# Window attention with the padding keys of its edge windows folded into three keys, and both edges of a head slot in one group

## What was changed

The real edge places are dealt anew: the corners of images 0 and 1 go to the right edge, those of images 2 and 3 to the low one, so each edge has 120 queries and 120 real keys. The padding keys of a window share q·k and v and differ in the relative term alone, a sum over rows and columns that splits into a product of exponentials. For each query the kernel now computes the logarithm of the summed exponentials of each of three blocks of padding and puts it into three rows of the relative queries; three keys stand for the blocks, 123 keys in all. One group holds both edges of a slot, one key tile each. The loop has 15 groups a layer where it had 18, and the three edge groups stand between full windows of slot 1. The stages of the padding run on GpSimd, VectorE and ScalarE in the order of `ROW_STEPS`.

```diff
-EDGE_QUERIES = (RIGHT, LOW)
-CORNER_PADS = EDGE * (WIN - EDGE)
-EDGE_KEYS = (RIGHT + WIN * (WIN - EDGE), LOW + CORNER_PADS + (WIN - EDGE) * WIN)
-CODED = 128 + CORNER_PADS
+MAX_ROW, PAD_ROW, ONE_ROW = 2 * WIN, 2 * WIN + 1, GROUP - 1
+SIDE_REAL = IMAGES * WIN * EDGE
+CORNER = EDGE * EDGE
+EDGE_REAL = SIDE_REAL + 2 * CORNER
+PADS = 3
+EDGE_KEYS = EDGE_REAL + PADS
+WINDOWS = IMAGES + 2
+PAD_BLOCKS = SLOTS * 2 * 4
...
+    right = [(b, r, w) for b in range(IMAGES) for r in range(SIDE if b < 2 else WIN) for w in range(WIN, SIDE)]
+    low = [(b, r, w) for b in range(IMAGES) for r in range(WIN, SIDE) for w in range(WIN if b < 2 else SIDE)]
...
+
+    out = np.zeros((GROUP, 2, EDGE_KEYS), np.float32)
+    out[MAX_ROW] = 1.0
+    for e, real in enumerate(_edge_places()):
+        for at, (b, r, w) in enumerate(real):
+            out[r % WIN, e, at] = out[WIN + w % WIN, e, at] = 4.0
+    for n in range(PADS):
+        out[PAD_ROW + n, :, EDGE_REAL + n] = 1.0
+    return np.tile(out, (4, 1, 1))
...
-RIGHT_WIN, LOW_WIN = IMAGES, IMAGES + 1
-GROUPS = [(slot, b) for slot in range(2) for b in range(IMAGES)]
-GROUPS += [(slot, b) for slot in range(SLOTS) for b in (RIGHT_WIN, LOW_WIN)]
+EDGES = IMAGES
+GROUPS = [(0, b) for b in range(IMAGES)] + [(1, 0), (1, 1), (0, EDGES), (1, 2), (1, EDGES), (1, 3), (2, EDGES)]
 GROUPS += [(SLOTS - 1, b) for b in range(IMAGES)]
...
+ROW_STEPS = dict(right_copied=1, low_copied=1, turned=1, largest=2, shifted=2, raised=1, summed=2, logged=1, scaled=1, filled=PADS, back=1)
...
+                def edge(slot):
+
+                    kind = slot % 2
+                    for e in range(2):
+                        codes = in_pieces(c["query_codes"][:, kind, e], e)
+                        for to, of, code in zip(in_pieces(m.edgeQ[:, slot, e], e), pieces(m.q[:, slot], e), codes):
+                            pool.tensor_tensor(to, of, code, ALU.add)
                     if slot == 2:
                         pool.wait_ge(s.k_moved, 16 * 4)
-                    pool.tensor_scalar(as_window(m.edgeK[:, slot, e], e), window(m.k[:, slot // 2], e),
-                                       c["slot_cols"][:, SLOTS + slot:SLOTS + slot + 1], None, ALU.mult).then_inc(s.edge_inputs, 1)
+                    for e in range(2):
+                        for to, of in zip(in_pieces(m.edgeK[:, slot, e], e), pieces(m.k[:, slot // 2], e)):
+                            pool.tensor_scalar(to, of, c["slot_cols"][:, SLOTS + slot:SLOTS + slot + 1], None, ALU.mult)
                     bias = wl["vecs"][:, 13 + slot:14 + slot]
-                    pool.tensor_scalar(m.edgeK[:, slot, e, real:CODED], c["key_codes"][:, kind, e, real:CODED], bias, None, ALU.add)
-                    pool.tensor_copy(m.edgeK[:, slot, e, CODED:], bias.broadcast_to([128, 3 * 128 - CODED]))
-                    pool.wait_ge(s.edge_inputs, edge_masked(n))
-                    pool.tensor_tensor(m.edgeK[:, slot, e, 0:real], m.edgeK[:, slot, e, 0:real], c["key_codes"][:, kind, e, 0:real], ALU.add)\
-                        .then_inc(s.edge_inputs, 1)
+                    pool.tensor_copy(m.edgeK[:, slot, :, EDGE_REAL:], bias.unsqueeze(2).broadcast_to([128, 2, PADS])).then_inc(s.edge_inputs, 1)
+                    pool.wait_ge(s.edge_inputs, edge_masked(slot))
+                    pool.tensor_tensor(m.edgeK[:, slot], m.edgeK[:, slot], c["key_codes"][:, kind], ALU.add).then_inc(s.edge_inputs, 1)
+
+                def shift_pads():
+
+                    pool.wait_ge(edge_rows, edge_row(l, "largest"))
+                    rel = m.edgeT[:, :, 0:2 * WIN].rearrange("k n (d i) -> k n d i", d=2)
+                    for part, at in enumerate((slice(0, EDGE), slice(EDGE, WIN))):
+                        least = m.padmax[:, :, :, part].unsqueeze(3).broadcast_to([128, PAD_BLOCKS, 2, at.stop - at.start])
+                        pool.tensor_tensor(m.padexp[:, :, :, at], rel[:, :, :, at], least, ALU.subtract).then_inc(edge_rows, 1)
+
+                def pad_rows():
+
+                    pool.wait_ge(edge_rows, edge_row(l, "scaled"))
+                    for n, (part_h, part_w) in enumerate(((0, 1), (1, 0), (1, 1))):
+                        pool.tensor_tensor(m.edgeT[:, :, PAD_ROW + n], m.padlog[:, :, 0, part_h], m.padlog[:, :, 1, part_w], ALU.add).then_inc(edge_rows, 1)
...
                 edge(0)
+                shift_pads()
                 edge(1)
+                pad_rows()
                 for n in range(N_GROUPS):
                     divide(n)
-                    if n + 2 < len(EDGES):
-                        edge(n + 2)
-                    elif n + 2 < len(EDGES) + IMAGES:
-                        b = n + 2 - len(EDGES)
+                    if n == 1:
+                        edge(2)
...
-                            e, keys = b - IMAGES, EDGE_KEYS[b - IMAGES]
-                            o = m.bank[j][0:queries(b), 0:keys]
-                            asking = queries_of(slot, b, j)[with_rel]
-                            asked = c["edge_keys"][row(j), e, 0:keys] if with_rel else m.edgeK[row(j), slot, e, 0:keys]
+                            e = step // 2
+                            o = m.bank[j][0:EDGE_REAL, EDGE_KEYS * e:EDGE_KEYS * (e + 1)]
+                            asking = queries_of(slot, b, j, e)[with_rel]
+                            asked = keys_of(slot, b, j, e)[with_rel]
...
-                        last = mm(m.bank[4 + j][:, cols * tile:cols * (tile + 1)], keys_of(slot, b, j, tile)[with_rel],
-                                  queries_of(slot, b, j)[with_rel], start=not with_rel, stop=bool(with_rel))
-                        if step == last_step:
+                        last = mm(m.bank[4 + j][key_rows(b), cols * tile:cols * (tile + 1)], keys_of(slot, b, j, tile)[with_rel],
+                                  queries_of(slot, b, j, tile)[with_rel], start=not with_rel, stop=bool(with_rel))
...
-                for tile in range(tiles):
+                for tile in range(2):
+                    out_at = slice(0, cols) if b < EDGES else slice(cols * tile, cols * (tile + 1))
                     for j in range(4):
-                        last = mm(m.bank[weighed_in(n)][row(j), 0:cols], values_of(slot, b, j, tile), m.probsT[:, n % P_RING, j, cols * tile:cols * (tile + 1)],
-                                  start=tile == 0, stop=tile == tiles - 1)
-                        if tile == tiles - 1:
+                        last = mm(m.bank[weighed_in(n)][row(j), out_at], values_of(slot, b, j, tile),
+                                  m.probsT[key_rows(b), n % P_RING, j, cols * tile:cols * (tile + 1)],
+                                  start=b == EDGES or tile == 0, stop=b == EDGES or tile == 1)
...
+                    if n == 0:
+                        act.wait_ge(edge_rows, edge_row(l, "shifted"))
+                        run(m.padexp[:], m.padexp[:], ACT.Exp, scale=4.0).then_inc(edge_rows, 1)
+                    elif n == 1:
+                        act.wait_ge(edge_rows, edge_row(l, "summed"))
+                        run(m.padlog[:], m.padsum[:], ACT.Ln).then_inc(edge_rows, 1)
...
+                def turn_rows():
+
+                    dve.wait_ge(edge_rows, edge_row(l, "low_copied"))
+                    dve.transpose(m.edgeT[:].rearrange("k n c -> k (n c)"), m.edgeR[:].rearrange("k s e q -> k (s e q)")).then_inc(edge_rows, 1)
+
+                def take_pad_max():
+
+                    dve.wait_ge(edge_rows, edge_row(l, "turned"))
+                    rel = m.edgeT[:, :, 0:2 * WIN].rearrange("k n (d i) -> k n d i", d=2)
+                    for part, at in enumerate((slice(0, EDGE), slice(EDGE, WIN))):
+                        dve.tensor_reduce(m.padmax[:, :, :, part], rel[:, :, :, at], AX, ALU.max).then_inc(edge_rows, 1)
+
+                def sum_pads():
+
+                    dve.wait_ge(edge_rows, edge_row(l, "raised"))
+                    for part, at in enumerate((slice(0, EDGE), slice(EDGE, WIN))):
+                        dve.tensor_reduce(m.padsum[:, :, :, part], m.padexp[:, :, :, at], AX, ALU.add).then_inc(edge_rows, 1)
+
+                def log_pads():
+
+                    dve.wait_ge(edge_rows, edge_row(l, "logged"))
+                    dve.scalar_tensor_tensor(m.padlog[:], m.padmax[:], 4.0, m.padlog[:], ALU.mult, ALU.add).then_inc(edge_rows, 1)
+
+                def turn_rows_back():
+
+                    dve.wait_ge(edge_rows, edge_row(l, "filled"))
+                    dve.transpose(m.edgeR[:].rearrange("k s e q -> k (s e q)"), m.edgeT[:].rearrange("k n c -> k (n c)")).then_inc(edge_rows, 1)
...
+                turn_rows()
                 take_max(2 * FIRST)
+                take_pad_max()
                 for n in range(N_GROUPS):
+                    if n == 1:
+                        sum_pads()
+                    elif n == 2:
+                        log_pads()
+                    elif n == 3:
+                        turn_rows_back()
```

(125 more changed lines are left out.)

100 lines of the change are left out of this document (49 added, 51 removed).

## What the kernel has to compute

```python
xp = jnp.pad(xn, ((0, 0), (0, pad_h), (0, pad_w), (0, 0)))   # 16x16 -> 28x28, windows of 14x14
xw = xp.reshape(B, nh, WS, nw, WS, C).transpose(0, 1, 3, 2, 4, 5).reshape(B * nh * nw, WS * WS, C)
qkv = (xw @ qkv_w + qkv_b).reshape(Bw, N, 3, NH, HD).transpose(2, 0, 3, 1, 4)   # 12 heads of 16
attn = jnp.einsum('bhnd,bhmd->bhnm', q * scale, k)
attn = attn.reshape(Bw, NH, WS, WS, WS, WS) + rel_h[..., :, None] + rel_w[..., None, :]
attn = jax.nn.softmax(attn.reshape(Bw, NH, N, N), axis=-1)
out = jnp.einsum('bhnm,bhmd->bhnd', attn, v)
x = shortcut + (out @ proj_w + proj_b, cut back to 16x16)
```

## Where the time went without the edit

| | before |
|---|---|
| time, median of 3 runs | 350.39 us (349.31 to 350.5) |
| span of the profiled execution | 348.5 us |
| PE, matmuls | 337.8 us busy (97%), 4462 records |
| PEld, weight loads | 256.6 us (74%) |
| DVE (VectorE) | 201.2 us (58%) |
| ACT (ScalarE) | 150.2 us (43%) |
| POOL (GpSimd) | 99.1 us (28%) |
| chain of waits that ended last | PE 89%, DVE 7% |

### Its profile

The page is one execution under the profiler, slowest core; times in us unless marked ns, Lnnn a source line. Parts: engine busy times, 40 slices in busy tenths (PEclk is TensorE's granted clock), DMA queues, the critical chain, the costliest instruction groups (busy, mean ns, idle before and its releaser), DMA issues.

```text
span 348.5 us, 10554 instructions
## 1 busy us (share of the span) xinstructions
PE 337.8 (97%) x4462; PEld 256.6 (74%) x4462; DVE 201.2 (58%) x479; ACT 150.2 (43%) x334; POOL 99.1 (28%) x186
## 2 busy tenths in 40 slices
PE   5999999999998999999999999999999899999997
PEld 3467788889976538977946778878987653998566
DVE  5646668777767500136773667877686750136482
ACT  3474155555556532024257315555556652202330
POOL 4000508985312039200000050998531204000000
PEclk9899999999999999999999999999999999999999
DMA  7972000000002003020021000000000000000002
GB/s 222 392 266 61 3 11 15 10 5 4 3 13 116 23 0 115 0 68 2 0 92 33 26 3 13 12 9 4 5 5 4 2 0 2 0 2 0 2 0 90
DMA packets 10304, 14.22 MB, mean 41 GB/s; under 512 B 3537, under 2 KB 7985, under 8 KB 10258
## 3 DMA queue, kind: packets, MB, share of 16 engines
q1 hardware_dynamic: 9634, 13.47, 12.1%
q10 hardware_dynamic: 624, 0.09, 0.2%
HBM read 11.30 MB, written 0.79 MB: 35 GB/s over the span
## 4 chain that ended last, share of the span: by engine, by line
PE 89%; DVE 7%; issue 1%; ACT 1%; DMA 1%; DVEq 0%
PE banks L965 18%; PE banks L937 12%; PE banks L1058 9%; PE banks L1076 9%; PE banks L984 7%; PE banks L894 6%; PE banks L857 5%; PE banks L828 2%; PE banks L1242 2%; PE banks L1089 2%; PE banks L817 2%; PE banks L1136 2%; PE banks L870 2%; PE banks L1106 1%; PE banks L1163 1%; PE banks L1189 1%
## 5 line engine op out<-in xcount | busy, mean ns | idle before, releaser
L1328 ACT ACTIVATE arena<-banks 128x392 f32<-128x392 f32 (+2 forms) x144 | 62.5, 486 | 50.3 <-PE banks L965 50.3
L937 PE MATMUL banks<-attention_arena 32*128 32x196 f32 x384 | 49.3, 356 | 0.9 <-DVE negmax L1505 0.4
L1508 DVE TENSOR_REDUCE negmax<-banks 128x4 f32<-128x784 f32 x40 | 39.0, 975 | 15.5 <-PE banks L937 15.3
L965 PE MATMUL banks<-attention_arena 32*128 32x196 f32 x384 | 47.2, 341 | 0.4 <-ACT arena L1328 0.4
L965 PE MATMUL banks<-attention_arena,keys 32*128 32x196 f32 x384 | 44.3, 323 | 0.0
L937 PE MATMUL banks<-keys,attention_arena 32*128 32x196 f32 x384 | 43.9, 323 | 0.0
L965 PEld LDWEIGHTS banks<-attention_arena 32*128 32x128 f32 x384 | 30.2, 183 | 6.6 <-issue 4.8
L1058 PE MATMUL banks<-yT,fc 128*128 128x512 f32 (+1 forms) x96 | 33.3, 607 | 0.0
L1076 PEld LDWEIGHTS banks<-fc,arena 128*128 128x128 f32 x192 | 31.1, 190 | 1.5 <-ACT arena L1342 1.5
L965 PEld LDWEIGHTS banks<-attention_arena,keys 32*128 32x128 f32 x384 | 32.1, 184 | 0.0
L1076 PE MATMUL banks<-fc,arena 128*128 128x192 f32 x192 | 31.7, 327 | 0.0
(11 more groups left out here) (172 smaller groups left out, 655.8 us busy)
## 6 DMA issues: line engine op xcount, KB each, us to landing
fc<-in_fc SPq DMA_DIRECT2D x2, 768.0 KB, 5.4
fc<-in_fc SPq DMA_DIRECT2D x2, 576.0 KB, 5.4
attention_arena<-negmaxT SPq DMA_DIRECT2D x68, 1.0 KB
rel<-in_rel SPq DMA_DIRECT2D x2, 448.0 KB, 5.5
x_tok<-in_x SPq DMA_DIRECT2D x4, 192.0 KB, 4.2
inverse<-in_inverse SPq DMA_DIRECT2D x1, 768.0 KB
edge_rel<-negmaxT SPq DMA_DIRECT2D x48, 0.5 KB
inverse<-in_space_back SPq DMA_DIRECT2D x1, 768.0 KB, 4.9
```

The costliest lines, as they stand in the source:

```text
L937: ins = mm(o, asking, asked, start=not with_rel, stop=bool(with_rel))
L965: last = mm(m.bank[4 + j][:, cols * tile:cols * (tile + 1)], keys_of(slot, b, j, tile)[with_rel], queries_of(slot, b, j)[with_rel], start= ...
L1328: run(m.probsT[:, n % P_RING, j, 0:cols], m.bank[4 + j][:, 0:cols], ACT.Exp).then_inc(s.probs, 1)
L1508: dve.tensor_reduce(at[:, 4 * part:4 * part + 4].rearrange("k (j a) -> k j a", a=2), m.banks[:, 2 * part:2 * part + 2, 0:2 * MAIN_KEYS].re ...
```

## Measured

Faster: a run takes 4.1% less time than it did.

In a first series the changed kernel took 336.09 us (334.29 to 365.16, 4 runs) against 349.85 (349.01 to 350.5), a ratio of 0.9591 with a 95% interval of 0.9541 to 0.9641.

A forecast was written before the change was run, and what follows sets the result against it. The prediction took TensorE, through its matmul records, to bound the attention loop. From 350.4 us it took 22.8 for fewer edge-group records and added 4 for the padding chain: about 331.5 us, range 325 to 339.

The forecast's parts named there:

- TensorE bounds the loop, so what counts are its records: Attention loop: TensorE is busy 12.00 of 12.00 us (inner groups) and 19.97 of 20.00 (edge groups), so matmul records count, not waits.
- Three edge groups at 41 to 44 ns a record, 9.8 to 10.6 us a layer, save 22.8 us in all: Edge groups of the attention loop: 240 records a layer replace 528, taking about 11.4 us from each layer, 22.8 in all.
- The chain gives back 4 us: Padding-folding chain on VectorE, ScalarE and GpSimd: costs 1.5 to 3 us a layer, 4 us in all; table loads only perhaps.
- Most of it fits in idle time: Chain's work in the inner window: VectorE busy 8.81, GpSimd 6.24 of 12.00 us, so most fits; first turn and maxima excepted.
- the chain could hold up the first groups for over 11 us a layer: First groups on VectorE, ScalarE and GpSimd: in-order queues lose the whole gain, kernel takes 353 us; chance of slower 0.03.

## Looking back

### Why the forecast held in direction and fell short in size

The main cause of the outcome is that TensorE has fewer matmuls to do. TensorE was busy for practically all of the attention loop before, and the change takes 576 of its 4462 records (a float32 matmul stands as two) away by doing three edge groups a layer where there were six. With the whole chain that folds the padding left out, the two attention loops took 99.6 us against 122.3 before, a gross gain of 22.6 us. It is TensorE's work that shrank and not its waiting: of the profiled span it was idle for 10.7 us before (348.5 less 337.8 busy) and for 10.9 in that run (327.1 less 316.2). Folding the padding then gives back 7.7 us in the loops (107.3 us), 6.8 us by the times, and 14.6 us remain (334.4 us against 349.0 on the same chip). The forecast was 22.8 us gross, 4 given back and about 18.9 net.

- *TensorE bounds the loop, so what counts are its records.* Right as against their columns. With half the columns in the scores of the edge groups the changed kernel took 335.5 us, a ratio of 0.958 to the kernel before, as the changed kernel itself; with the first scores of the old edge groups cut from 280 or 320 columns to 128 the old kernel took 350.52 us against 350.54 (its loops 121.6 us against 122.3). At the price that inner groups would suggest, 5.5 and 8 us of columns were taken out. But the groups fell along with the records, from 18 to 15 a layer, and no run took away one without the other. A group has two pauses of TensorE's starts in both kernels, some 0.30 us ahead of the weighing of its values and 0.26 behind it (62.36 to 62.66 and 59.50 to 59.76 us before, 72.90 to 73.21 and 70.05 to 70.31 after), so by an estimate from these up to 6 x 0.56 = 3.4 of the 22.6 us may belong to the groups.
- *Three edge groups at 41 to 44 ns a record, 9.8 to 10.6 us a layer, save 22.8 us in all.* Right in size: 22.6 us by the loops, which puts three edge groups at about 21.6 - 11.3 = 10.3 us. Read from a run that had them in one block they took 10.8, or 45 ns a record. That this average stayed where the forecast put it is measured; what sets it is not shown.
- *The chain gives back 4 us.* This is the term that was mis-sized: 6.8 us by the times, 7.7 by the loops. VectorE's share was priced well (0.97 + 0.90 + 0.91 + 0.26 + 0.97 = 4.0 us a layer, 4.5 forecast) and mostly fitted into its idle time: the chain without its table loads costs 1.5 us in both layers together. But the table loads were named as a mere possibility, and no time was put down for them. ScalarE loads the logarithm's table and then the exponential's again, 1.28 us each, in each layer, between the exponentials that TensorE waits for. With a copy in place of the logarithm the kernel took 329.2 us, 5.2 us less. The trace of the kernel before already showed 1.28 us for each of its eight table loads.
- *Most of it fits in idle time.* This held for VectorE and not for ScalarE. ScalarE had idle time in each group, but in pieces of some 0.5 and 0.8 us, each of them a wait for TensorE. The logarithm with its loads is one piece of 2.9 us, so TensorE ran out of work and stood still for 2.3 us. An engine half idle can still be on the path when the insertion is longer than the piece it falls into.
- *A further 1.4 us came from the clock.* After that wait TensorE's granted clock was 0.50 for about three microseconds, in one layer of the two, and the gap between two groups was 6.70 us there and 5.30 in the other. With the copy in place of the logarithm the wait and the fall are both gone. The forecast had no such term.
- *On the other side, the chain could hold up the first groups for over 11 us a layer.* It did hold up the early groups, by the mechanism named, but by 3.5 to 4.2 us a layer in the loops. A small part is a second wait of TensorE, 0.35 us in one layer and 0.51 in the other, for the rows turned back by VectorE ahead of the first edge group.

The Trainium skill, "ScalarE: Activation LUTs", section "What ACT_TABLE_LOAD costs", states about 1283 ns for a load, and the trace agrees with 1.28 us. It adds about 1380 ns of draining for each switch. Here the load starts as the exponential ends (49.17 us) and the logarithm begins 0.02 us behind it, and the four loads with the fall of the clock cost 5.2 us together, so no such draining shows in this trace. The section "Table sets: the hidden batching unit" has a rule that a logarithm and then an exponential need one load, as one set holds both. This trace differs: a load stands before each logarithm and another before the exponential that follows it, and the measurement decides.

That the placement of the edge groups between inner ones was part of the change made no difference: in one block the kernel took 334.15 us.

The 41 to 47 ns a record are an average over a group, and the trace shows that columns do count above some size. TensorE's timeline of the kernel before, pairs of turned scores that follow each other in the same rows, in an inner group and in an edge group:

```profile
60.20 0.33 PE L965 MATMUL banks<-attention_arena,keys 32*128 32x196 f32 x2
...
60.37 0.33 PE L965 MATMUL banks<-attention_arena,keys 32*128 32x196 f32 x2
...
74.56 0.28 PE L965 MATMUL banks<-edge_rel,edge_keys 32*128 32x112 f32 x2
74.67 0.28 PE L965 MATMUL banks<-edge_q,edge_k 32*128 32x112 f32 x2
```

And with half the columns in the scores of the changed kernel's edge groups:

```profile
73.21 0.27 PE L1035 MATMUL banks<-edge_q,edge_k 32*123 32x60 f32 x2
73.31 0.27 PE L1035 MATMUL banks<-edge_rel,edge_keys 32*123 32x60 f32 x2
```

With 196 columns a pair comes every 0.17 us, with 112 every 0.11, and with 60 still every 0.10 to 0.11. So between 60 and some 120 columns a pair costs the same, and there the records are what counts. Its weights keep 123 columns when the scores are halved, so their loading may set this pace; that was not tried. Why the old edge groups gained nothing from shorter first scores, 280 and 320 columns being far above that size, stays open. The Trainium skill, "TensorE: Matmul & The Clock Gate", section "LDWEIGHTS (loading the stationary operand)", says that a load's time goes by its columns and not by its rows. The trace agrees: 184 ns for 32 rows and 190 for 128 rows with 128 columns each, 105 ns with 32 columns.

### What to carry to other kernels

Where TensorE is full with small matmuls that each need weights, count the instructions that a change removes, and test the columns before crediting them: in the scores of the edges they were worth nothing that the times show, and removing 576 records, with the groups that held them, was worth 22.6 us. Before adding a function to ScalarE inside a loop of another function, look whether it brings two table loads (1.28 us each here), add them to the price and place the piece against the longest single idle stretch, not against the idle share. A stall of the matmul engine can cost more than its own length, since the clock may fall behind it (1.2 to 1.4 us more here, in one layer of two).

### What was not expected of the hardware

After an idle stretch of 2.29 us TensorE's granted clock went from 1.00 to 0.50 and came back about three microseconds later (between 52 and 56 us in layer L0); after a like wait of about 2.3 us in layer L1 it stayed at 1.00. In the run with the edge groups in one block it was the other layer that had the long gap and the fall (5.30 us in L0, 6.53 in L1), and with half the columns in the edge scores again the first (6.71 and 5.31). So the same wait of the same program costs 1.2 to 1.4 us more or not.
